# Extra identity products on TensorE in its long waits, in a two-layer vision tower

## The chip, the cores and the metric

The kernel runs on one core of one Trainium2 chip. The metric is the device time of one execution in microseconds. In the text "TensorE" is the matmul engine (PE, with its weight loads as PEld), VectorE is DVE, ScalarE is ACT, GpSimd is POOL, and SyncE (SP) issues most of the DMAs.

## What is computed

Eight images of 3 x 256 x 256 go through two transformer layers; an image's 256 rows are its tokens, each 256 wide. Cut to what matters:

```python
h = tok(x)                         # grey image, 3x3 edge filters, |.| summed and halved
h = h + attn0(layernorm(h))        # 16 heads of 16, softmax over 256 keys, projection
h = h + ternary(layernorm(h))      # product with a ternary 256x256 weight
h = h + attn1(layernorm(h))        # exp features (64 a head), linear attention, projection
h = h + ffn(layernorm(h))          # gate and up to 704, silu, down; inputs, hidden values
                                   # and weights rounded to int8 steps, with ONE scale over all tokens
```

The extra products of the change compute nothing that is read.

## The kernel before

There are two blocks, one behind the other, with a barrier of all engines between them. In each block every engine runs its own list of instructions in order, and semaphores tie the lists together.

**Block 1** (`per_image_layers`) does everything up to the second attention, image by image, in a software pipeline written out by hand. Each engine has a function `step(i)`; in TensorE's (L1252) the step works on image i (queries and keys of layer 0, row scores), i-1 (softmax attention, ternary product, queries and keys of layer 1) and i-2 (features and linear attention), and on the edges of image i+1. `run_steps` (L78) writes the first and last steps out and runs the middle ones in a hardware loop, so `first(b)` is true only in a step that is written out. What matters here of TensorE's list:

- `conv` (L1032): edge products of an image, from columns that a DMA writes and reads back (`columns_in`).
- `turn_tokens` (L1049): turns the normalised tokens; then `queries_keys` (L1056) and `value_product` (L1078).
- `row_scores` (L1091): eight groups of score products, alternately into two PSUM buffers. They need the "stack", the three bf16 parts of queries and keys which 12 DMAs copy into place (`stack_in`), issued by SyncE in `stack_part` (L381). VectorE reduces each group to its row maxima (`score_max`, L696).
- `turn_max` (L1082) turns these maxima, a DMA appends them to the queries, and `column_scores` (L1119) make the scores again, transposed, for ScalarE's exponential (L913).
- Layer 1: `features` (L1145), `key_values` (L1171), `query_features` (L1159), `linear_heads` (L1195), `turn_heads` (L1135), `turn_normalised` (L1207), `project` (L1212).

A PSUM place is taken with `fill` (L102), which waits for the reader of what was there before. VectorE also prepares the feed forward weights while it is in image 0's step (`round_weights`, L584), and TensorE turns them ahead of image 1's row scores (`turn_weights`, L1228). GpSimd writes the constants at the start; the last of them is the bf16 identity (`identb`, L508).

**Block 2** (`gated_feed_forward`) takes all tokens in four chunks. A maximum over all tokens is first spread over the partitions by a product (`over_partitions`, L1639), which VectorE's reduction L1505 feeds, and gives the scale with which VectorE rounds the chunks (L1509). TensorE turns them (`turn_input`, L1595) and makes gate and up products (`hidden`, L1612). Then comes a second maximum, over the hidden values (L1574), again through `over_partitions`, and for each chunk rounding on ScalarE and VectorE and the product down (`output`, L1627).

```python
over_partitions(0); turn_input(0); hidden(0, True)
with nc.tensor.Fori(1, CHUNKS) as c: hidden(c)
over_partitions(1)
for c in range(CHUNKS): output(c)
```

Of the kernel before, what the change touches and what calls it, by code (L numbers as in the profile page):

```python
# [27 lines left out]
P = 128  # L28
# [112 lines left out]
def per_image_layers(nc, x, scharr, w0, b0, wp0, bp0, wt, w1, b1, wp1, bp1, pm, clip_x, clip_d, wg, wu, wd,  # L141
                     hall, xall, ident, identb, ones, small, stat, wT, wdT, scale, dcols, sig, xmaxs):

    with ExitStack() as ctx:
# [870 lines left out]
        def _(pe):  # L1015
# [6 lines left out]
            def fill(name, i, reader, per, count, lag):  # L1022
                return buffers[PLACE[name]].fill(pe, i, reader, per, count, lag)

            def turn(src, dst):

                for c in range(KC):
                    for t in range(T):
                        last = tr(dst[:, c * S + t * P:c * S + (t + 1) * P], src[:, t, c * P:(c + 1) * P], ident[:])  # L1029
                return last  # L1030

            def conv(i, k, o):  # L1032

                b, edges = i + k, place("edges")
                if o == 0:
                    fill("edges", i, edge_abs, 1, 1, -k)
                    pe.wait_ge(columns_in, b * N_COLS + N_COLS)
                    if first(b):
                        pe.wait_ge(taps_in, N_TAPS)  # L1040
                        pe.wait_ge(bands, BANDS)
                for n in range(STRIPS):
                    q, t = n % 4, n // 4
                    last = mm(edges[STRIP * q:STRIP * (q + 1), o, t * D:(t + 1) * D], wconv[:, o, :], columns[0:CONV_ROWS, n, :],  # L1044
                              start=True, stop=True)
                if o == 1:
                    last.then_inc(conv_ps, 1)

            def turn_tokens(i, k, site):  # L1049
                dst = fill(f"turn{site}", i, xt_done[site], 1, 1, -k)  # L1050
                if first(i + k) and site == 0:
                    pe.wait_ge(consts, N_CONST)
                pe.wait_ge(ln_done[site], (i + k) * 2 + 2)
# [28 lines left out]
            def turn_max(i, k, L):  # L1082
                b = i + k
                fill(f"max{L}", i, mt_done[L], 1, 1, -k)
                pe.wait_ge(msplit[L], b * 4 + 4)
                for t in range(T):
# [4 lines left out]
            def row_scores(i, k, groups):  # L1091

                b = i + k
                if groups[0] == 0:
                    pe.wait_ge(stack_in[0], b * N_STACK[0] + N_STACK[0])
                for g in groups:
                    t = g // 4
                    dst = scores[g % 2].fill(pe, i, smax[0], GROUPS, g + 1, -k)
                    for j in range(4):
                        n = 4 * (g % 4) + j  # L1100
# [18 lines left out]
            def column_scores(i, k, groups):  # L1119

                b = i + k
                if groups[0] == 0:
                    pe.wait_ge(mrow_in[0], b * 16 + 16)
                    if first(b):
                        pe.wait_ge(ones_rows, 2)
                for g in groups:
                    dst = scores[g % 2].fill(pe, i, exp_done, GROUPS, g + 1, -k)
                    for j in range(2):
                        n = 2 * g + j
# [5 lines left out]
            def turn_heads(i, k, L):  # L1135

                heads.fill(pe, i, norm_done[L], 1, 1, -k)
                pe.wait_ge(outt_done[L], i + k + 1)
# [6 lines left out]
            def features(i, k, qk, t):  # L1145

                b = i + k
                if qk == 0 and t == 0:
                    pe.wait_ge(stack_in[1], b * N_STACK[1] + N_STACK[1])
                    if first(b):  # L1150
                        pe.wait_ge(pms_in, N_PMS)
                reader = (smax[1], ksub)[qk]
                dst = scores[t].fill(pe, i, reader, 2, t + 1, -k)
                for n in range(NH):
# [16 lines left out]
            def key_values(i, k):  # L1171
# [3 lines left out]
                dst = fill("kv", i, kvt_done, 1, 1, -k)  # L1175
                pe.wait_ge(v_done[1], b + 1)
                pe.wait_ge(kexp, b * 2 + 2)
                for half in range(2):
# [16 lines left out]
            def linear_heads(i, k):  # L1195

                b = i + k
                heads.fill(pe, i, outt_done[1], 1, 1, -k)
                pe.wait_ge(qexp, b * 2 + 2)
                pe.wait_ge(kv_done, b * 2 + 2)  # L1200
# [6 lines left out]
            def turn_normalised(i, k, L):  # L1207
                dst = fill(f"heads{L}", i, at_done[L], 1, 1, -k)
                pe.wait_ge(norm_done[L], i + k + 1)
                turn(ao, dst).then_inc(at_ps[L], 1)  # L1210
# [125 lines left out]
def gated_feed_forward(nc, hres, xall, ident, identb, small, stat, wT, wdT, scale, dcols, sig, xmaxs, out):  # L1336

    with ExitStack() as ctx:
# [251 lines left out]
        def _(pe):  # L1591
            mm = nc.tensor.matmul
            tr = nc.tensor.transpose

            def turn_input(c):  # L1595
                if c >= 2:
                    pe.wait_ge(xqt_done, c - 1)
                pe.wait_ge(xq_done, c + 1)
                for kc in range(KC):
# [12 lines left out]
            def hidden(c, first=False):  # L1612

                for m in range(MC):
                    if not (first and m < GU):
                        up_read(c, m - GU)
                    if first and m in BETWEEN:
                        turn_input(BETWEEN[m])
                    if m == 0:
                        pe.wait_ge(xqt_done, c + 1)  # L1620
                    for i in range(2):
# [4 lines left out]

            def output(c):  # L1627
                pe.wait_ge(hq_done, c * 2 + 2)
                for j in range(2):
# [9 lines left out]
            def over_partitions(k):  # L1639

                pe.wait_ge(xmax, k + 1)
                mm(down[1][:, 0:P], stat[:, 8 + k:9 + k].to_broadcast([P, P]), ident[:], start=True,  # L1644
                   stop=True).then_inc(all_max_ps, 1)
# [44 lines left out]
```

## Time and profile before

| | us |
|---|---|
| median of 3 runs | 546.36 (543.67 to 546.91) |
| the profiled execution | 545.86 |
| its span, first to last instruction | 544.1 |
| TensorE matmuls busy | 410.8 (75%) |
| TensorE weight loads busy (beside them) | 288.9 (53%) |
| VectorE busy | 392.8 (72%) |
| ScalarE busy | 247.2 (45%) |
| GpSimd busy | 67.9 (12%) |

The span is one execution, taken by the hardware profiler; times in the trace are microseconds from its start. Engines run side by side, so busy shares don't add up.
### The profile page before, as it was taken

How to read it: one execution, taken by the hardware profiler on the slowest of the kernel's cores; microseconds unless marked ns; L12 is line 12 of the kernel's file. 1: busy time of each engine (PE TensorE's matmuls, PEld its weight loads, DVE VectorE, ACT ScalarE, POOL GpSimd, SP SyncE). 2: the span in 40 equal slices, each digit the busy share in tenths (PEclk: the TensorE clock that was granted, in tenths of full speed). 3: DMA queues.
4: the chain of work that ended last, by engine and by line, in shares of the span. 5: the costliest groups of instructions: out<-in, count | busy, mean ns of one | idle time of the engine just before them, and what ended most of it. 6: DMA issues, size and time to landing. Idle time of an engine off the chain costs nothing. (4 is left out here: it accounts for less than half of the span.)

```text
span 544.1 us, 9833 instructions
## 1 busy us (share of the span) xinstructions
PE 410.8 (75%) x3740; PEld 288.9 (53%) x3740; DVE 392.8 (72%) x729; ACT 247.2 (45%) x329; POOL 67.9 (12%) x119
## 2 busy tenths in 40 slices
PE   0374498788799699979979988996995854649644
PEld 0152265556577467757757766774754643323233
DVE  1254896848896988789699798868876274179977
ACT  1130265174357338435734733662472313129684
POOL 6000101100101102011110110101010010003300
PEclk9995589899799999989999998997998985669969
DMA  3648517156225605632560570413050040000003
GB/s 112 172 101 257 185 45 156 58 136 160 82 64 136 176 3 118 161 95 61 134 179 0 137 170 9 98 35 105 1 119 3 1 117 2 1 1 0 0 20 135
DMA packets 45089, 48.23 MB, mean 89 GB/s; under 512 B 5634, under 2 KB 38148, under 8 KB 45060
## 3 DMA queue, kind: packets, MB, share of 16 engines
q1 hardware_dynamic: 45006, 47.78, 33.6%
q8 instruction: 19, 0.31, 0.2%
q14 instruction: 10, 0.08, 0.1%
q10 hardware_dynamic: 54, 0.05, 0.0%
HBM read 18.03 MB, written 4.21 MB: 41 GB/s over the span
## 5 line engine op out<-in xcount | busy, mean ns | idle before, releaser
L700 DVE TENSOR_REDUCE negm<-score 128x4 f32<-128x1024 f32 x64 | 75.8, 1219 | 22.8 <-PE score L1101 22.4
L1101 PE MATMUL score<-ks,qs 96*128 96x256 bf16 x256 | 43.5, 314 | 35.2 <-DMA ks<-parts 29.3
L913 ACT ACTIVATE pt<-score 128x1024 f32<-128x1024 f32 x64 | 62.1, 1026 | 14.8 <-PE score L1131 14.2
L1066 PE MATMUL bank<-xt,wqkv 128*128 128x256 f32 x256 | 65.4, 407 | 1.6 <-ACT xt L884 1.6
L1066 PEld LDWEIGHTS bank<-xt,wqkv 128*128 128x128 f32 x256 | 49.9, 202 | 15.6 <-issue 7.7
L1101 PEld LDWEIGHTS score<-ks,qs 96*128 96x128 bf16 x256 | 24.6, 109 | 52.0 <-DMA ks<-parts 32.8
L530 POOL TENSOR_TENSOR hb<-h,bproj 128x512 f32<-128x512 f32 x16 | 20.3, 1270 | 213.5 <-DVE h L744 133.9
L1131 PE MATMUL score<-qs,ks 99*128 99x256 bf16 x256 | 37.3, 285 | 6.8 <-DMA qs<-mt 5.5
L896 ACT ACTIVATE qkf<-bank,bqk 128x256 f32<-128x256 f32 x64 | 26.7, 467 | 32.8 <-PE bank L1066 32.8
L918 ACT ACTIVATE kp<-kp,small 128x1024 f32<-128x1024 f32 x16 | 18.4, 1149 | 44.3 <-DVE kp L715 44.3
L1074 PE MATMUL bank<-wproj,at 128*128 128x256 f32 x128 | 32.8, 401 | 4.5 <-ACT at L955 4.5
L1115 PE MATMUL heads_out<-pt,va 128*32 128x256 f32 x512 | 35.1, 393 | 0.0
L1131 PEld LDWEIGHTS score<-qs,ks 99*128 99x128 bf16 x256 | 23.4, 101 | 21.3 <-ACT pt L913 6.2
L1044 PE MATMUL heads_out<-columns,wconv 102*32 102x256 f32 x256 | 17.2, 413 | 18.2 <-DMA columns<-padded_gray 18.2
L519 POOL TENSOR_TENSOR vare<-mv,small 128x2 f32<-128x2 f32 x32 | 6.2, 195 | 196.5 <-DVE mv L646 196.5
L1074 PE MATMUL bank<-wqkv,xt 128*128 128x256 f32 x128 | 30.4, 380 | 0.5 <-ACT mt L906 0.5
L884 ACT ACTIVATE xt<-bank 128x512 f32<-128x512 f32 x24 | 14.3, 596 | 35.9 <-PE bank L1029 35.9
L1074 PEld LDWEIGHTS bank<-wproj,at 128*128 128x128 f32 x128 | 24.1, 198 | 8.8 <-ACT at L955 5.9
L708 DVE TENSOR_REDUCE negm<-score 128x16 f32<-128x1024 f32 x16 | 18.9, 1220 | 13.6 <-PE score L1155 13.6
L906 ACT ACTIVATE mt<-bank 48x256 bf16<-48x256 bf16 x16 | 6.0, 377 | 49.2 <-PE bank L1087 49.2
L922 ACT ACTIVATE qp<-score,small 128x1024 f32<-128x1024 f32 x16 | 17.1, 1110 | 23.2 <-PE score L1167 23.2
L1623 PE MATMUL gu<-xqT,ffn_wt 128*128 (+1 forms) x96 | 24.4, 401 | 2.7 <-DVE hid L1542 1.5
(163 smaller groups left out, 787.3 us busy)
## 6 DMA issues: line engine op xcount, KB each, us to landing
qks<-parts SPq DMA_DIRECT2D x48, 256.0 KB, 4.3
xin<-in_x SPq DMA_DIRECT2D x8, 768.0 KB, 5.2
columns<-padded_gray SPq DMA_DIRECT2D x24, 256.0 KB
qs<-parts SPq DMA_DIRECT2D x48, 128.0 KB, 2.4
ks<-parts SPq DMA_DIRECT2D x48, 128.0 KB, 2.5
padded_gray<-gpad SPq DMA_DIRECT2D x8, 258.0 KB, 2.6
out_h<-hall SPq DMA_DIRECT2D x8, 256.0 KB, 2.1
wqkv<-in_L_attn_w_qkv SPq DMA_DIRECT2D x1, 768.0 KB, 6.7
```

Source lines behind the costliest of these rows:

```text
L530: g.tensor_tensor(hb[L][:], h[2 * L][:], bproj[L][:].unsqueeze(1).to_broadcast([P, T, D]), ALU.add).then_inc(hb_done[L], 1)
L700: v.tensor_reduce(negm[0][:, t, n:n + 4], score[g % 2][:, :, :].rearrange("p a (b s) -> p (a b) s", b=2), AX.X, ALU.max, negate=True).then ...
L708: v.tensor_reduce(negm[1][:, t, :], feats[t], AX.X, ALU.max, negate=True).then_inc(smax[1], 1)
L896: a.activation(qkf[L][:, j, :], place(f"{'qk'[qk]}{L}")[:, c * S:(c + 1) * S], ACT.Identity, bias=bqk[L][:, j:j + 1], scale=0.25 if qk == ...
L913: a.activation(pt[:, g % 4].rearrange("p h t s -> p h (t s)"), score[g % 2][:, :, :], ACT.Exp).then_inc(exp_done, 1)
L918: a.activation(kp[:, g, :], kp[:, g, :], ACT.Exp, bias=small[:, 4:5]).then_inc(kexp, 1)
L1066: last = mm(dst[:, c * S:(c + 1) * S], wqkv[L][:, kc, col:col + P], xt[:, kc, :], start=(kc == 0), stop=(kc == KC - 1))
L1074: last = mm(dst[:, t * D:(t + 1) * D], lhs[:, kc, t * P:(t + 1) * P], w[:, kc, :], start=(kc == 0), stop=(kc == KC - 1))
L1101: last = mm(dst[:, j // 2, (j % 2) * S:(j % 2 + 1) * S], qs0[0:STACK, n, t * P:(t + 1) * P], ks0[0:STACK, n, :], start=True, stop=True)
L1115: last = mm(o_slots[VW * j:VW * (j + 1), r, :], va[0][:, kt, 4 * r + j, :], pt[:, g % 4, j % 2, kt, :], start=(kt == 0), stop=(kt == T - 1))
L1131: last = mm(dst[:, j, kt * S:(kt + 1) * S], ks0[0:AUG, n, kt * P:(kt + 1) * P], qs0[0:AUG, n, :], start=True, stop=True)
L1623: last = mm(gu[m % GU][:, i, :], wT[i][:, kc, m * P:(m + 1) * P], xqT[:, c, kc * CTOK:(kc + 1) * CTOK], start=(kc == 0), stop=(kc == KC - 1))
```

## The change

A helper `keep_busy(dst, n)` issues n products of the bf16 identity (128x128) with the identity repeated four times (512 columns) into a PSUM place that is free at that point. It is called, ahead of a wait, at these places:

- image 0: 38 before the edges, 20 before the first turn of tokens, 36 before the row scores, 8 before the turned maxima, 11 before the column scores;
- images 1 to 6: 8 before the row scores;
- image 7: 16 before the row scores, 14 before the second turn of tokens, 18 before the features, 3 before the turned maxima of layer 1, 18 before the key-value products, 4, 4 and 5 before the heads, their turn and the turn of the normalised heads;
- feed forward: 16 before the first maximum's product, 10 before the first turn, 3 before the first gate product, 9 before the second maximum's product (behind a new wait for the last hidden product), and 20, 5, 5, 1 before the products down of the four chunks.

In three functions the wait for a semaphore moves behind the `fill`. The wait for the constants moves from the first turn to the first edges. The core of the diff:

```diff
+            spare = identb[:].unsqueeze(1).to_broadcast([P, 4, P])
+            def keep_busy(dst, n):
+                for _ in range(n):
+                    mm(dst, identb[:], spare, start=True, stop=True)
+            def last_image(b):
+                return isinstance(b, int) and b == IMG - 1
...
                     fill("edges", i, edge_abs, 1, 1, -k)
+                    if first(b):
+                        pe.wait_ge(consts, N_CONST)
+                        keep_busy(edges[:, 0, :], 38)
                     pe.wait_ge(columns_in, b * N_COLS + N_COLS)
...
                 if first(i + k) and site == 0:
-                    pe.wait_ge(consts, N_CONST)
+                    keep_busy(dst[:, :], 20)
+                if last_image(i + k) and site == 1:
+                    keep_busy(dst[:, :], 14)
                 pe.wait_ge(ln_done[site], (i + k) * 2 + 2)
...
+                if first(b) and L == 0:
+                    keep_busy(bank[PLACE["max0"]][:, :], 8)
+                if last_image(b) and L == 1:
+                    keep_busy(bank[PLACE["max1"]][:, :], 3)
                 pe.wait_ge(msplit[L], b * 4 + 4)
...
-                if groups[0] == 0:
-                    pe.wait_ge(stack_in[0], b * N_STACK[0] + N_STACK[0])
                 for g in groups:
                     t = g // 4
                     dst = scores[g % 2].fill(pe, i, smax[0], GROUPS, g + 1, -k)
+                    if g == 0:
+                        if first(b):
+                            keep_busy(dst[:, 0, :], 36)
+                        if last_image(b):
+                            keep_busy(dst[:, 0, :], 16)
+                        if not first(b) and not last_image(b):
+                            keep_busy(dst[:, 0, :], 8)
+                        pe.wait_ge(stack_in[0], b * N_STACK[0] + N_STACK[0])
...
-                if groups[0] == 0:
-                    pe.wait_ge(mrow_in[0], b * 16 + 16)
-                    if first(b):
-                        pe.wait_ge(ones_rows, 2)
                 for g in groups:
                     dst = scores[g % 2].fill(pe, i, exp_done, GROUPS, g + 1, -k)
+                    if g == 0:
+                        if first(b):
+                            keep_busy(dst[:, 0, :], 11)
+                            pe.wait_ge(ones_rows, 2)
+                        pe.wait_ge(mrow_in[0], b * 16 + 16)
...
                 pe.wait_ge(v_done[1], b + 1)
+                if last_image(b):
+                    keep_busy(dst[:, :], 18)
                 pe.wait_ge(kexp, b * 2 + 2)
...
+            def keep_busy(n):
+                for _ in range(n):
+                    mm(gu[2][:, 1, :], identb[:], spare, start=True, stop=True)
...
+                if c == 0:
+                    keep_busy(10)
                 pe.wait_ge(xq_done, c + 1)
...
                     if m == 0:
+                        if first:
+                            keep_busy(3)
                         pe.wait_ge(xqt_done, c + 1)
...
             def output(c):
+                keep_busy((20, 5, 5, 1)[c])
                 pe.wait_ge(hq_done, c * 2 + 2)
...
+                if k == 1:
+                    pe.wait_ge(hid_done, CHUNKS * NDU)
+                keep_busy((16, 9)[k])
                 pe.wait_ge(xmax, k + 1)
```

The places not shown (features, heads, their turns in image 7) have the same form.

## Rows read from the trace of the kernel before

**Rows 1.** TensorE's waits: line waited for, us in total, times, longest.
```profile
PE score L1101 <- DMA ks<-parts: 29.3, 8, 9.2
```
**Rows 2.** Stretches, first row score to first layer-1 query product, images 2 to 7.
```profile
core 0: us, PE busy (x) PEld busy (x) DVE busy (x) ACT busy (x) POOL busy (x), PEclk, DMA share, GB/s
138.09:152.63 14.54, 13.86 (x147) 9.82 (x147) 11.63 (x20) 5.90 (x8) 0.88 (x2) 0.80 0.16 53
187.19:200.58 13.39, 12.71 (x146) 9.13 (x147) 10.48 (x18) 5.32 (x8) 0.89 (x2) 0.87 0.19 57
234.18:248.01 13.83, 13.12 (x146) 9.09 (x147) 11.57 (x20) 5.78 (x8) 0.88 (x2) 0.88 0.17 55
281.58:293.98 12.40, 11.68 (x147) 7.86 (x147) 11.57 (x20) 5.70 (x8) 0.89 (x2) 1.00 0.18 62
327.39:341.07 13.68, 12.93 (x146) 9.08 (x147) 11.63 (x20) 5.79 (x8) 0.89 (x2) 0.88 0.00 1
375.06:388.93 13.87, 13.19 (x146) 9.52 (x147) 11.26 (x20) 4.98 (x7) 0.89 (x2) 0.84 0.01 2
```
**Rows 3.** VectorE's timeline, images 0 and 1: start, duration, [idle before, releaser].
```profile
49.06 9.42 DVE L700 TENSOR_REDUCE negm<-score 128x4 f32<-128x1024 f32 x8 [8.04 <-PE score L1101]
...
81.37 0.36 DVE L730 RECIPROCAL rec<-heads_out 128x32 f32<-128x32 f32 x1 [0.52 <-PE heads_out L1141]
...
93.33 4.62 DVE L700 TENSOR_REDUCE negm<-score 128x4 f32<-128x1024 f32 x4 [2.96 <-PE score L1101]
```
**Rows 4.** TensorE's timeline, gate products of the feed forward stage.
```profile
485.18 3.59 PE L1623 MATMUL gu<-xqT,ffn_wt 128*128 128x512 bf16 x8 [1.11 <-ACT xqT L1441]
...
505.54 2.76 PE L1623 MATMUL gu<-xqT,ffn_wt 128*128 x12 [0.23 <-DVE hid L1542]
```
**Rows 5.** TensorE's timeline, images 0 to 2.
```profile
17.88 3.64 PE L1044 MATMUL heads_out<-columns,wconv 102*32 102x256 f32 x32 [17.88 <-DMA columns<-padded_gray]
26.54 1.08 PE L1029 MATMUL bank<-ident,xn_tokens 128*128 128x128 f32 x4 [5.02 <-DVE xn_tokens L652]
28.47 6.75 PE L1066 MATMUL bank<-xt,wqkv 128*128 128x256 f32 x16 [0.84 <-ACT xt L884]
...
36.87 1.93 PE L1044 MATMUL heads_out<-columns,wconv 102*32 102x256 f32 x32
47.99 1.89 PE L1101 MATMUL score<-ks,qs 96*128 96x256 bf16 x8 [9.19 <-DMA ks<-parts]
...
92.68 1.05 PE L1101 MATMUL score<-ks,qs 96*128 96x256 bf16 x8 [0.65 <-DMA ks<-parts]
...
152.63 3.69 PE L1066 MATMUL bank<-xt,wqkv 128*128 128x256 f32 x16
```
**Rows 6.** GpSimd's timeline, the last constant.
```profile
6.14 0.29 POOL L508 CAST identb<-ident 128x128 bf16<-128x128 f32 x1
```
**Rows 7.** TensorE's timeline, layer 1 of image 3 and of the last image.
```profile
283.38 1.10 PE L1184 MATMUL bank<-kp,va 128*32 128x64 f32 x64
...
418.98 1.09 PE L1029 MATMUL bank<-ident,xn 128*128 128x128 f32 x4 [5.03 <-DVE xn L652]
...
455.79 1.93 PE L1184 MATMUL bank<-kp,va 128*32 128x64 f32 x64 [4.74 <-ACT kp L918]
...
461.59 3.48 PE L1203 MATMUL heads_out<-qp,kvd 128*64 128x256 f32 x16 [1.26 <-ACT qp L922]
...
470.69 3.75 PE L1074 MATMUL bank<-wproj,at 128*128 128x256 f32 x8 [0.78 <-ACT at L955]
```
**Rows 8.** The barrier between the blocks: duration in ns, start on TensorE.
```profile
L144 PEldq EVENT_SEMAPHORE  x1: 51/51/51, 479.1 to 479.1; - x1
```
**Rows 9.** TensorE's timeline, the products of the two maxima.
```profile
479.43 0.79 PE L1644 MATMUL down<-ident,stat 128*128 128x128 f32 x2 [4.98 <-DVE stat L1505]
...
516.49 0.80 PE L1644 MATMUL down<-ident,stat 128*128 128x128 f32 x2 [3.94 <-DVE stat L1574]
```
**Rows 10.** VectorE's timeline, its last hidden product.
```profile
513.71 0.74 DVE L1542 SCALAR_TENSOR_TENSOR hid<-gu,ffn_scale_x,act_gate 128x512 f32 x1
```
**Rows 11.** Span and mean granted clock of the core.
```profile
core 0: 544.1 us, clock 0.896
```

More of the change, by code:

```diff
@@ L1135, in turn_heads @@
             def turn_heads(i, k, L):
+                if last_image(i + k) and L == 1:
+                    keep_busy(place("heads1"), 4)
                 heads.fill(pe, i, norm_done[L], 1, 1, -k)
@@ L1147, in features @@
                 b = i + k
+                reader = (smax[1], ksub)[qk]
+                dst = scores[t].fill(pe, i, reader, 2, t + 1, -k)
                 if qk == 0 and t == 0:
+                    if last_image(b):
+                        keep_busy(dst[:, 0, :], 18)
                     pe.wait_ge(stack_in[1], b * N_STACK[1] + N_STACK[1])
@@ L1151, in features @@
                         pe.wait_ge(pms_in, N_PMS)
-                reader = (smax[1], ksub)[qk]
-                dst = scores[t].fill(pe, i, reader, 2, t + 1, -k)
                 for n in range(NH):
@@ L1176, in key_values @@
                 pe.wait_ge(v_done[1], b + 1)
+                if last_image(b):
+                    keep_busy(dst[:, :], 18)
                 pe.wait_ge(kexp, b * 2 + 2)
@@ L1198, in linear_heads @@
                 heads.fill(pe, i, outt_done[1], 1, 1, -k)
+                if last_image(b):
+                    keep_busy(heads_out[:, 0, :], 4)
                 pe.wait_ge(qexp, b * 2 + 2)
@@ L1208, in turn_normalised @@
                 dst = fill(f"heads{L}", i, at_done[L], 1, 1, -k)
+                if last_image(i + k) and L == 1:
+                    keep_busy(dst[:, :], 5)
                 pe.wait_ge(norm_done[L], i + k + 1)
@@ L1593, in _ @@
             tr = nc.tensor.transpose
+            spare = identb[:].unsqueeze(1).to_broadcast([P, 4, P])
+            def keep_busy(n):
+                for _ in range(n):
+                    mm(gu[2][:, 1, :], identb[:], spare, start=True, stop=True)
             def turn_input(c):
```

## The prediction

> **What bounds the kernel now.** I read the page first (TensorE has the largest busy share, VectorE is next, and the clock row dips below full in many slices), then TensorE's list of waits, then its timeline beside the granted clock. The list shows what the change aims at: ahead of an image's row scores TensorE waits for the stacked keys eight times, 29.3 us in all, 9.2 us the longest [rows 1]. What such a wait leaves behind is seen in six stretches of equal work, from the first row score to the first query product of the next layer, for images 2 to 7 [rows 2]. Image 5 ran at clock 1.00 and took 12.40 us; the others, with 0.80 to 0.88, took 14.54, 13.39, 13.83, 13.68 and 13.87 us. So after a wait TensorE often works at 1.2 GHz instead of 2.4, and the loss is on the path: 2.14 + 0.99 + 1.43 + 1.28 + 1.47 = 7.3 us. It is not the bound everywhere: VectorE runs on through image 0's row scores (9.42 us for eight reductions) and has only 0.52 us of idle ahead of 81.37 us [rows 3]. So head start gained on TensorE alone between 48 and 81 us comes to nothing.
>
> **What one extra product costs.** It is a 128x128 stationary against 512 columns, in bf16. The nearest rows are the gate products of the same form [rows 4]: 3.59/8 = 0.449 us each at half clock, 2.76/12 = 0.230 us at full. I use these as the two ends. The Trainium skill, "TensorE: Matmul & The Clock Gate", section "Wait — 56ns, not 53.3ns?", puts consecutive starts N/1.2 GHz apart cold and N/2.4 GHz plus 2.5 ns warm, as an estimate 0.427 and 0.216 us; by it each of the sums below would shrink by some 5%, and none would change sign. From rest, dense work got to full clock some 4 to 5 us later: the eight products at 485.18 us are all slow [rows 4], and 16 query and key records at 28.47 us took 6.75 us, where sixteen at 152.63 us took 3.69 [rows 5]. So a run of products from rest has about 10 slow ones (4.5 us), and the rest fast.
>
> **Head (image 0).** The edge product needs columns that land at 17.88 us. The bf16 identity is ready at 6.14 + 0.29 = 6.43 us [rows 6]. 38 products: 4.5 + 28 x 0.230 = 10.9 us, to 17.4 us, just inside. Then the edge products take 1.93 us (image 1, at 36.87) instead of 3.64: 1.71 off. 20 products, 4.6 us, fit in the 5.02 us before the first turn, which goes from 1.08 to about 0.60: 0.48 off. Queries and keys go from 6.75 to 3.69 us: 3.06 off [all rows 5]. The waits between are on VectorE, ScalarE and DMAs that start when this work ends, so 5.25 us pass on: the stacked keys would land at 47.99 - 5.25 = 42.7 us. But TensorE first does image 1's edge products, whose columns are tied to VectorE and gain only 1.71 us. They landed by 36.87, so now by 35.2 at the latest, and TensorE is free for them from 31.7; I take 33.5, and 35.4 for their end. The 36 products behind them take 8.3 us, to 43.7. The scores wait for their own filler: 1.0 us back. Net 4.3; ends 1 us (clock falls in between, or the DMAs don't move) and 5.3. The first score group at full clock gives VectorE its start 0.45 us sooner. The 8 and 11 ahead of the turned maxima and column scores come after a stretch in which TensorE works about half the time, so they may be slow: 19 products are 4.4 us at full clock and 8.5 at half. I take 0.3 us of loss, ends 0 and 1.7. The faster column scores bring nothing (VectorE, above). Image 1 has a wait of only 0.65 us [rows 5], and VectorE is idle for 2.96 us there (the row at 93.33) [rows 3], thus TensorE is on the path: 8 x 0.230 = 1.84, 1.2 us of delay. Head in all: 4.3 + 0.45 - 0.3 - 1.2 = 3.2 us gained.
>
> **Images 2 to 7.** The remaining waits of [rows 1] are 29.3 - 9.2 - 0.65 = 19.4 us over six, 3.2 on average. 8 products at 0.230 fill 1.84 us, 16 fill 3.7 us of the last one. About 1 us of idle is left. A 0.65 us wait was followed by eight records in 1.05 us, the full rate [rows 5], where those at 47.99 took 1.89. So I expect nearly all six stretches to be like image 5's: of the 7.3 us I take 6.6, ends 2 and 7.3. The loop body grows by eight products; nothing else is queued behind them that was not behind the wait.
>
> **Tail of the last image.** From 418.98 us the work is one chain [rows 7]. Ahead of it 14 products take 3.2 of 5.03 us, 1.8 us stay idle, so half a chance of a fall; full clock would give 1.09 - 0.60, 1.94 - 1.10 and about 1.0 on the ternary product: 2.3 us, I take 1.1. Behind 455.79 us: the key-value products 1.93 to 1.10, two feature groups 0.4 each, the heads 3.48 to about 1.9, the turn 1.09 to 0.60, the projection 3.75 to 1.85 (half of the 3.69 for sixteen): 0.8 + 0.8 + 1.5 + 0.5 + 1.8 = 5.4. The 18 fillers before it need 4.1 us of 4.74 at full clock, but 8.1 when slow. I take 4.9 for the tail, ends 1 and 5.8. The small counts (3 to 5) are shorter than the gaps between those pieces.
>
> **Feed forward stage.** Here the change costs. TensorE's 4.98 us of idle before 479.43 [rows 9] lies before the barrier between the two blocks: its release reaches TensorE at 479.1 [rows 8], and the 16 products are issued in the new block. The maximum that TensorE waits for is there 0.3 us later, at 479.4. So the 16 stand in the path almost whole: from rest 4.5 + 6 x 0.230 = 5.9 us, ending at 485.0 instead of 479.43: 5.6 us lost (ends 3.4 and 6.9: all fast, all slow). Behind them the clock is up: the reduction by product 0.79 to 0.4, the first turn about 0.45, the first eight gate products 3.59 to 1.84 [rows 4, 9], less what VectorE's last rounding takes back: 1.8 us gained, ends 1 and 2.6. At the second maximum the 9 products start after VectorE's last product, 513.71 + 0.74 = 514.45 [rows 10], and need 2.07 us where the wait ends at 516.49 [rows 9]: nothing if fast, 2.0 us if slow after 2 us of idle; I take 0.5. The 20, 5, 5 and 1 ahead of the output products I cost at nothing: VectorE and ScalarE set the pace there; without that cover a slow 20 would be 9 us, from 517.3 to 526.3, some 3 us later than now. Net 5.6 - 1.8 + 0.5 = 4.3 lost.
>
> **Sum.** 3.2 + 6.6 + 1.1 + 4.9 - 4.3 = 11.5 us off the profiled execution's 545.86 (span 544.1 and 1.8 around it): 534.4 us. The median of the runs before is 546.36, 0.5 above that execution, within their spread of 543.67 to 546.91.
>
> **Rivals.** *The clock falls all the same.* About 1 to 2 us of idle is left in each wait, and in image 3 the fall came with the scores already running (its first eight took the full rate). Then the middle and half the tail gain little: 534.4 + 4.6 + 2.5 = 541.5 us. For it: five falls in six waits that were not much longer. Against: none after the short one. Chance 0.20.
> *The 16 at the block's entry are cheap:* all fast, because the clock holds over the barrier, with the whole gain behind them: 534.4 - 3 = 531.4, with the other terms at their upper ends too, 527. Against: nearly 5 us of idle, and the same gap was followed by slow products. Chance 0.12.
> *The fillers run slow and outlast their waits:* slower than before. The place is every wait after rest; the price 0.449 a product. All slow: 38 take 17.1 from 6.4 us (+5.7), 36 take 16.2 of 9.2 (+7.0), 8 take 3.6, past the middle waits by 0.4 to 2.9 (+5), the last image's 14, 16, 18 and 18 take 29.6 of some 19.5 (+10), 16 at the entry +6.9, 9 and 20 +5: some 40 us and no gain, 586 us. It decides from the point where some 40 of the products on the path stay slow, as 40 x 0.22 = 9 us with their followers slow eats the 11.5 gained. Against: dense gate products do get to full clock. Such a case in part gives 549 us. Chance 0.06.
> *It does not act:* small gains cancel small delays, 545 us. Chance 0.05.
> *All throttled time comes back.* The mean granted clock of the execution was 0.896 [rows 11], so 0.104 x 544.1 = 56.6 us of full-clock time were withheld; were all of it on the path, 489 us. The Trainium skill, "TensorE: Matmul & The Clock Gate", section "Terms", has the penalty as the throttled time times one minus the ratio, which is this sum. Against it the first stretch of [rows 2]: 0.20 x 14.54 = 2.9 withheld, 2.14 lost, and most of the rest passes in waits. Chance 0.01.
> The forecast: 0.56, its own range 530 to 538.5.
>
> **Range and chances.** The measurement tells about 1% of this kernel's time from no change, 5.5 us: below 540.9 is faster. The forecast and the cheap entry lie there (0.68), the last rival too (0.01), and some half of the falling clock: 0.80 in all. Within 1%: the other half and the case of no effect, less a little for the part that slips beyond, 0.13. Slower: 0.07. Range 528 to 542: it takes in the forecast, nearly all of the first rival and most of the second.
>
> **What would show it.** Full-rate edge products and queries of image 0 and the scores near 43.5 us; row-score stretches of 12.4 us with clock near 1.00 in all middle images; a tail chain some 5 us shorter; and between barrier and first maximum product some 6 us of fillers that were not there. I am wrong if the clock dips after the filled waits as before, if the fillers at the entry are over before the maximum is, or if the head's gain is lost in the DMAs.

## The result

The changed kernel takes 536.95 us (median of 4 runs, 534.34 to 539.14) beside 545.01 us for the kernel before (4 runs, 543.52 to 546.91). The ratio is 0.9867, with a 95% interval of 0.9832 to 0.9902: some 7 us, or 5 to 9 us, faster (the two medians lie 8.1 us apart). The forecast was 534.4 us in a range of 528 to 542; by the ratio the gain is about six tenths of the forecast 11.5 us. The profiled execution took 536.2 us with a span of 534.4 us, 9.7 us shorter than the span before, and a mean granted clock of 0.968 where it was 0.896 [rows 11].

Where the 9.7 us come from is seen when both spans are cut at the same six points: the first row score of images 0, 1 and 2, image 7's first query product of layer 1, the release of the barrier, and the end. First before, then after; the first number behind the stretch is its length, the third from the end is the granted clock.

```profile
0.00:47.99 47.99, 15.06 (x92) 9.69 (x93) 13.65 (x36) 8.01 (x12) 10.08 (x33) 0.93 0.53 139
47.99:92.68 44.69, 34.93 (x250) 21.07 (x251) 36.55 (x69) 17.63 (x22) 4.38 (x6) 0.73 0.58 163
92.68:138.09 45.41, 36.02 (x316) 25.93 (x316) 33.30 (x56) 19.72 (x31) 5.16 (x8) 0.95 0.45 114
138.09:388.93 250.84, 224.77 (x2284) 166.43 (x2285) 208.47 (x388) 128.07 (x176) 31.19 (x52) 0.95 0.37 94
388.93:479.10 90.17, 59.19 (x571) 43.75 (x570) 46.31 (x98) 31.25 (x41) 6.89 (x12) 0.81 0.16 37
479.10:544.10 65.00, 40.77 (x228) 22.06 (x228) 54.47 (x84) 42.49 (x49) 10.16 (x8) 0.84 0.10 33
```

```profile
0.00:50.09 50.09, 34.90 (x187) 17.13 (x187) 13.74 (x36) 8.02 (x12) 10.13 (x33) 0.90 0.72 184
50.09:94.69 44.60, 37.75 (x279) 22.27 (x277) 35.19 (x69) 18.44 (x25) 4.37 (x6) 0.89 0.45 106
94.69:140.90 46.21, 37.62 (x325) 26.72 (x324) 34.02 (x58) 19.07 (x29) 5.18 (x8) 0.96 0.45 113
140.90:382.79 241.89, 227.52 (x2332) 163.60 (x2333) 207.90 (x387) 127.49 (x176) 31.30 (x52) 1.00 0.39 98
382.79:466.30 83.51, 67.17 (x637) 44.41 (x636) 46.31 (x98) 31.16 (x41) 6.93 (x12) 0.96 0.17 40
466.30:534.40 68.10, 52.89 (x297) 26.99 (x297) 54.36 (x84) 42.51 (x49) 10.20 (x8) 0.97 0.09 31
```

The start up to image 0's row scores is 2.1 us longer, the next two stretches give 0.1 back and take 0.8. The middle images gain 8.95 us and the last image 6.66, and the feed forward stage costs 3.1. The busy time of TensorE is no guide: it grew by 47 us, as the fillers alone are busy for 79.6 us, while all its other work shrank by 32.5.

**The middle images.** These are the stretches of [rows 2] after the change. Clock 1.00 in all six; five are as short as the one good stretch of before (12.40 us) or shorter, and the sixth took 12.55. It is one execution; the experiments below show that a dip can come back in these waits with the same fillers in them.

```profile
140.90:152.93 12.03, 11.35 (x147) 7.96 (x147) 10.89 (x19) 5.53 (x8) 0.89 (x2) 1.00 0.19 62
187.12:199.15 12.03, 11.34 (x146) 7.96 (x147) 11.05 (x19) 5.69 (x8) 0.89 (x2) 1.00 0.20 64
232.71:245.06 12.35, 11.64 (x146) 7.86 (x147) 11.52 (x20) 5.70 (x8) 0.89 (x2) 1.00 0.19 62
278.56:290.96 12.40, 11.69 (x146) 7.84 (x147) 11.57 (x20) 5.70 (x8) 0.89 (x2) 1.00 0.19 63
324.29:336.84 12.55, 11.76 (x146) 7.85 (x147) 11.73 (x20) 5.69 (x8) 0.89 (x2) 1.00 0.00 1
370.58:382.79 12.21, 11.50 (x146) 7.90 (x147) 11.38 (x20) 4.99 (x7) 0.89 (x2) 1.00 0.01 2
```

**The head.** TensorE's timeline, beside [rows 5]. `L1030` is the filler product; the added lines have moved the line numbers of the others (the edge products L1044 to L1057, the row scores L1101 to L1126).

```profile
17.34 1.93 PE L1057 MATMUL heads_out<-columns,wconv 102*32 102x256 f32 x32 [0.99 <-DMA columns<-padded_gray]
19.21 4.49 PE L1030 MATMUL bank<-identb 128*128 128x512 bf16 x20
24.22 0.66 PE L1039 MATMUL bank<-ident,xn_tokens 128*128 128x128 f32 x4 [0.52 <-DVE xn_tokens L652]
25.71 3.69 PE L1081 MATMUL bank<-xt,wqkv 128*128 128x256 f32 x16 [0.84 <-ACT xt L884]
...
37.47 3.64 PE L1057 MATMUL heads_out<-columns,wconv 102*32 102x256 f32 x32 [6.34 <-DMA columns<-padded_gray]
41.04 9.21 PE L1030 MATMUL score<-identb 128*128 128x512 bf16 x36
```

Down to 31.1 us each line is close to what was forecast: edges 1.93, turn 0.66 (0.60 forecast), queries and keys 3.69. Then TensorE waits 6.34 us for image 1's columns, drops to half clock (3.64 us for the same edge products), and runs its 36 fillers behind that, until 50.2 us. The scores, which waited for the stack before, now wait for fillers.

**The last image and the feed forward entry.** Beside [rows 7] and [rows 9]:

```profile
443.25 5.61 PE L1030 MATMUL bank<-identb 128*128 128x512 bf16 x18
448.79 1.10 PE L1216 MATMUL bank<-kp,va 128*32 128x64 f32 x64
...
452.67 1.95 PE L1237 MATMUL heads_out<-qp,kvd 128*64 128x256 f32 x16 [0.24 <-ACT qp L922]
...
459.73 1.97 PE L1089 MATMUL bank<-wproj,at 128*128 128x256 f32 x8 [0.78 <-ACT at L955]
466.44 5.30 PE L1636 MATMUL gu<-identb 128*128 128x512 bf16 x16 [4.75 <-PEq L144]
471.58 0.38 PE L1695 MATMUL down<-ident,stat 128*128 128x128 f32 x2
...
476.51 1.90 PE L1670 MATMUL gu<-xqT,ffn_wt 128*128 128x512 bf16 x8 [0.47 <-ACT xqT L1477]
```

The wait of 4.75 us is still there, ahead of the 16 fillers and not filled by them: it ends with the barrier (`PEq L144`). The product that spreads the maximum starts 5.1 us behind the fillers' start.

### The profile page after: what moved, and what is told of

Its sections match the earlier page's. It is cut to its first block and busy times, and to the rows that moved or that the text cites. A ratio compares the mean times of both kernels' runs of the same rounds, so it can differ in the third digit from the quotient of the medians.

```text
span 534.4 us, 10444 instructions
## 1 busy us (share of the span) xinstructions
PE 457.8 (86%) x4052; PEld 301.1 (56%) x4052; DVE 391.5 (73%) x729; ACT 246.7 (46%) x329; POOL 68.1 (13%) x119
## 5 line engine op out<-in xcount | busy, mean ns | idle before, releaser
L1081 PE MATMUL bank<-xt,wqkv 128*128 128x256 f32 x256 | 62.5, 394 | 1.6 <-ACT xt L884 1.6
L1081 PEld LDWEIGHTS bank<-xt,wqkv 128*128 128x128 f32 x256 | 47.9, 194 | 14.6 <-issue 7.7
L1126 PE MATMUL score<-ks,qs 96*128 96x256 bf16 x256 | 38.6, 284 | 13.7 <-DMA ks<-parts 6.3
L1157 PE MATMUL score<-qs,ks 99*128 99x256 bf16 x256 | 35.7, 276 | 5.1 <-DMA qs<-mt 3.0
L1126 PEld LDWEIGHTS score<-ks,qs 96*128 96x128 bf16 x256 | 22.1, 100 | 28.6 <-DMA ks<-parts 9.2
L1089 PE MATMUL bank<-wproj,at 128*128 128x256 f32 x128 | 31.0, 385 | 4.5 <-ACT at L955 4.5
L1030 PE MATMUL score<-identb 128*128 128x512 bf16 x129 | 30.8, 391 | 0.6 <-DVE kp L715 0.6
L1089 PEld LDWEIGHTS bank<-wproj,at 128*128 128x128 f32 x128 | 23.0, 190 | 8.3 <-ACT at L955 5.7
L1057 PE MATMUL heads_out<-columns,wconv 102*32 102x256 f32 x256 | 17.2, 413 | 9.1 <-DMA columns<-padded_gray 9.1
```

What stands on the lines that cost most here:

```text
L1030: mm(dst, identb[:], spare, start=True, stop=True)
L1081: last = mm(dst[:, c * S:(c + 1) * S], wqkv[L][:, kc, col:col + P], xt[:, kc, :], start=(kc == 0), stop=(kc == KC - 1))
L1089: last = mm(dst[:, t * D:(t + 1) * D], lhs[:, kc, t * P:(t + 1) * P], w[:, kc, :], start=(kc == 0), stop=(kc == KC - 1))
L1126: last = mm(dst[:, j // 2, (j % 2) * S:(j % 2 + 1) * S], qs0[0:STACK, n, t * P:(t + 1) * P], ks0[0:STACK, n, :], start=True, stop=True)
L1157: last = mm(dst[:, j, kt * S:(kt + 1) * S], ks0[0:AUG, n, kt * P:(kt + 1) * P], qs0[0:AUG, n, :], start=True, stop=True)
```

## The experiments

All ratios are to the kernel before, run on the same chip. Every run is the changed kernel with filler counts altered; two of them also have a filler at a new place. "Stretch" means what it means in [rows 2].

**Counts all 0, waits moved as in the change.** In both helpers:

```diff
-                for _ in range(n):
+                for _ in range(0):
```

> All filler counts 0; the moved waits stay. Theory (the gain is TensorE's clock, made by the fillers): as before, 545 us, ratio 0.997 to 1.003, row-score stretches of images 2 to 7 of 13 to 14.5 us with dips of the clock. Rival (the waits behind the fill give part of the gain): 541 us or less, ratio below 0.993.

Measured: ratio 1.0007 (0.998 to 1.0034). The six stretches took 13.58, 13.76, 12.36, 13.56, 13.82 and 14.39 us, and clock 1.00 was in one of them alone. The moved waits change nothing that can be told; the gain is the fillers'.

**Without the 36.**

```diff
-                            keep_busy(dst[:, 0, :], 36)
+                            keep_busy(dst[:, 0, :], 0)
```

> The change without the 36 products before image 0's row scores. Theory (image 1's column DMAs share the DMA engines with the stack, land at 37.5 us, the clock falls, and the 36 then outlast the stack's arrival): row scores of image 0 start at 43 to 44.5 us instead of 50.1, about 5.5 us less than the change, ratio to before 0.974 to 0.980. Rival (the stack itself lands only near 50 us, because the DMA engines stay full until 52 us): row scores still near 49 us, ratio as the change, 0.985 to 0.989.

Measured: 0.9749 (0.9711 to 0.9786), 1.2% better than the change. TensorE's timeline of this run:

```profile
36.27 3.64 PE L1057 MATMUL heads_out<-columns,wconv 102*32 102x256 f32 x32 [4.51 <-DMA columns<-padded_gray]
42.76 1.89 PE L1126 MATMUL score<-ks,qs 96*128 96x256 bf16 x8 [2.85 <-DMA ks<-parts]
```

The stack lands at 42.76 us, 5.2 us before 47.99, as forecast and just ahead of the band of 43 to 44.5 expected here, and the rival falls: the scores start 7.3 us sooner than in the changed kernel. Not all of that is the 36's, as the edges of image 1 also came 1.2 us sooner here; the section on the prediction has pairs of traces with like heads, by which the 36 cost 4.2 to 5.8 us. That the scores start at half clock (1.89) costs 0.4 us in the first group (VectorE starts 1.07 us behind them, 0.64 at full clock); then VectorE sets the pace with 1.2 us a group.

The 1.2% is that of the ratio. This profiled execution took 535.20 us, the slowest of its six, and its span is only 1.0 us shorter than the changed kernel's: of the 7.3 us 6.7 are left at image 1's scores and 1.6 at image 7's query product. Two of its six stretches dip (13.45 us behind a wait with 2.17 us left idle, 13.46 behind 1.77), with the same 8 and 16 fillers in those waits as in the changed kernel.

**Without the 16 at the entry of the feed forward block.**

```diff
-                keep_busy((16, 9)[k])
+                keep_busy((0, 9)[k])
```

> The change without the 16 products at the entry of the feed forward block. Theory (they stand in the path, 5.1 us, since the barrier ends the wait): the first maximum's product 0.2 us behind the barrier; the next 10 run slow, 4.4 us in a wait of 2.8, and gate products are partly slow: net 3 us less than the change, ratio 0.979 to 0.984. Rival (the slow clock behind costs as much as they do): within 1 us of the change.

Measured: 0.9767 (0.9731 to 0.9802), a little more than expected; the 16 did stand in the path, and the rival falls.

```profile
466.13 0.79 PE L1695 MATMUL down<-ident,stat 128*128 128x128 f32 x2 [4.98 <-DVE stat L1541]
466.71 4.43 PE L1636 MATMUL gu<-identb 128*128 128x512 bf16 x10
...
472.93 1.67 PE L1670 MATMUL gu<-xqT,ffn_wt 128*128 128x512 bf16 x7 [0.69 <-ACT xqT L1477]
```

From the release of the barrier (465.8) to the first gate product are 7.1 us, and 10.2 in the changed kernel (466.3 to 476.5). So the trace puts the price at 3.1 us, and the ratios at 1.0% or 5.4 us, with an uncertainty of over 2 us. The 10 fillers are all slow here (0.443 each) and pass their wait by about 1.2 us, yet they bring the gate products to full clock.

**Only the 8 of images 1 to 6 and the 16 of image 7.** All other counts, of the feed forward stage too, are 0:

```diff
-                        keep_busy(edges[:, 0, :], 38)
+                        keep_busy(edges[:, 0, :], 0)
...
-                keep_busy((20, 5, 5, 1)[c])
+                keep_busy(0)
...
-                keep_busy((16, 9)[k])
+                keep_busy(0)
```

> Only the 8 before the row scores of images 1 to 6 and the 16 of image 7. Theory: image 1 pays 1.2 us, images 2 to 7 gain 7 to 8: 6 us off, ratio 0.986 to 0.990, stretches of 12.0 to 12.5 us at clock 1.00. Rival (full clock there needs the clock kept up from the head on): dips remain, ratio 0.994 to 1.000.

Measured: 0.9908 (0.9872 to 0.9943), a little short of the expected band but within its interval. The six stretches took 12.45, 12.02, 12.41, 12.42, 12.57 and 12.44 us, all at clock 1.00, after a head that ran slow as before. So the fillers in those waits do it without those of the head, and the rival falls. The first and the worst of them:

```profile
137.92:150.37 12.45, 11.65 (x146) 7.82 (x147) 11.62 (x20) 5.72 (x8) 0.89 (x2) 1.00 0.19 63
...
321.62:334.19 12.57, 11.78 (x147) 7.86 (x147) 11.74 (x20) 5.70 (x8) 0.88 (x2) 1.00 0.00 1
```

**Only 3 instead of 8 (and instead of 16),** in the kernel of the last paragraph.

```diff
-                            keep_busy(dst[:, 0, :], 16)
+                            keep_busy(dst[:, 0, :], 3)
...
-                            keep_busy(dst[:, 0, :], 8)
+                            keep_busy(dst[:, 0, :], 3)
```

> Only 3 products before the row scores of images 1 to 7, nothing elsewhere. Theory (what counts is how much of the wait stays idle, here some 2 us): dips of the clock stay in three or more of images 2 to 7, stretches of 13 to 14 us there, and no delay in image 1: ratio 0.994 to 1.000. Rival (any work in the wait keeps the clock up): stretches near 12.4 us in all, ratio 0.985 to 0.990.

Measured: 0.9994 (0.997 to 1.0019). Five of six stretches dip, though TensorE did some work in each wait:

```profile
133.11 0.82 PE L1030 MATMUL score<-identb 128*128 128x512 bf16 x3
135.85 1.18 PE L1126 MATMUL score<-ks,qs 96*128 96x256 bf16 x8 [1.93 <-DMA ks<-parts]
```

```profile
135.85:149.69 13.84, 13.03 (x146) 9.03 (x147) 11.52 (x20) 5.79 (x8) 0.89 (x2) 0.88 0.18 56
...
278.46:290.87 12.41, 11.69 (x147) 7.87 (x147) 11.58 (x20) 5.70 (x8) 0.89 (x2) 1.00 0.19 63
```

With 1.93 us left idle the clock fell, and with 1.97 us, in the image whose stretch is the second line, it held. Some work in the wait is not enough by itself; at this size the two outcomes lie side by side. Nor do eight products always keep the clock: in the runs without the 36, without the 16, without the last image's fillers, and with 18 ahead of the barrier, the stretch of image 2 dips with its eight in place. One of them, of the run without the last image's fillers, behind 1.67 us left idle, where the changed kernel had 1.66 and held:

```profile
137.10:150.55 13.45, 12.77 (x147) 9.20 (x147) 10.87 (x19) 5.51 (x8) 0.89 (x2) 0.87 0.17 56
```

**Only the head (38, 20, 8, 11), without the 36.** All other counts are 0:

```diff
-                    keep_busy(dst[:, :], 14)
+                    keep_busy(dst[:, :], 0)
...
-                            keep_busy(dst[:, 0, :], 36)
+                            keep_busy(dst[:, 0, :], 0)
...
-                            keep_busy(dst[:, 0, :], 8)
+                            keep_busy(dst[:, 0, :], 0)
...
-                keep_busy((16, 9)[k])
+                keep_busy(0)
```

> Of the change only image 0's 38, 20, 8 and 11, without the 36. Theory: all of the head's gain and nothing of the rest: row scores of image 0 at 43 us, 5 us before those of before (47.99), and image 1's about 4.5 us earlier: ratio 0.989 to 0.993. Rival (a start gained at the head is given back at weight loads and DMAs by image 1): ratio 0.997 to 1.001.

Measured: 0.9939 (0.991 to 0.9968), in between, just outside the expected band. The rival of "all given back" falls; the size of what stays is known only to 1.7 to 4.9 us.

```profile
42.39 1.82 PE L1126 MATMUL score<-ks,qs 96*128 96x256 bf16 x8 [3.03 <-DMA ks<-parts]
```

Beside the trace with all counts 0, this one starts image 0's scores 4.5 us sooner (42.39 against 46.85), image 1's 4.5 (86.87 against 91.32), image 2's 3.0 (133.70 against 136.69), and its span is 3.1 us shorter. So a third of the head's gain is given back between the scores of images 1 and 2, where the wait for the stack grew from 2.94 to 4.10 us, and the rest stays to the end.

**20 fillers moved ahead of image 1's columns, 8 left of the 36.**

```diff
+                    if isinstance(b, int) and b == 1:
+                        keep_busy(edges[:, 0, :], 20)
                     pe.wait_ge(columns_in, b * N_COLS + N_COLS)
...
-                            keep_busy(dst[:, 0, :], 36)
+                            keep_busy(dst[:, 0, :], 8)
```

> The change, with 20 products ahead of image 1's wait for its columns, and 8 instead of 36 before image 0's row scores. Theory (the long idle of image 0 now lies ahead of the edges, 6.3 us, and the clock fell there): edges of image 1 at 36 to 37.5 us in 1.93 us instead of 3.64, scores near 43 us at full clock; about the same total as without the 36, since VectorE sets the pace behind: ratio 0.972 to 0.977. Rival (the clock, not the late start, is what image 0 pays): 3 us better than without the 36, ratio below 0.970.

Measured: 0.9739 (0.97 to 0.9778), the same as without the 36.

```profile
32.02 4.48 PE L1030 MATMUL heads_out<-identb 128*128 128x512 bf16 x20
38.10 1.93 PE L1059 MATMUL heads_out<-columns,wconv 102*32 102x256 f32 x32 [1.60 <-DMA columns<-padded_gray]
...
44.70 1.54 PE L1128 MATMUL score<-ks,qs 96*128 96x256 bf16 x8 [2.83 <-DMA ks<-parts]
```

The edges do run at full clock (1.93), though they came later than expected, at 38.1; the scores start at 44.70 us and not at 43. So the rival falls: the clock bought there does not bring the 3 us more. The scores start 1.9 us later than without the 36, so this run doesn't show that it brings nothing at all.

**All three out: the 36, image 1's 8 and the entry's 16; 6 instead of 10 before the first turn.**

```diff
-                            keep_busy(dst[:, 0, :], 36)
+                            keep_busy(dst[:, 0, :], 0)
...
-                        if not first(b) and not last_image(b):
+                        if not first(b) and not last_image(b) and not (isinstance(b, int) and b == 1):
...
-                    keep_busy(10)
+                    keep_busy(6)
...
-                keep_busy((16, 9)[k])
+                keep_busy((0, 9)[k])
```

> The change without the 36 of image 0, without the 8 of image 1, without the 16 at the entry of the feed forward block, and with 6 instead of 10 before its first turn. Theory (each of these stood in the path and the prices add): 0.9749 for the first, less 0.8 to 0.9% for the entry, 0.2% for image 1 and 0.1% for the 4 products: ratio to before 0.960 to 0.966, 523 us. Rival (they share one slack, so the gains overlap): no better than the better of the two single removals, 0.972 to 0.976.

Measured: 0.9621 (0.9585 to 0.9656), 523.79 us, the best kernel of the study and 2.5% below the changed one. The two large removals give 1.2 and 1.0% singly; together with the small ones it is 2.5%. Within the intervals the prices add, so they lay in different places of one path.

**18 fillers as TensorE's last work before the barrier**, put into the kernel of the last paragraph, with the 10 restored.

```diff
             run_steps(nc.tensor, step, 2, 1)
+            keep_busy(score[0][:, 0, :], 18)
```

> The three-out kernel with 18 products as the last work of TensorE before the barrier (some 4.1 us in 4.7 to 5.0 us of idle), and 10 again before the first turn of the feed forward block. Theory (the idle that the 16 were meant for lies before the barrier): the barrier opens no later, the first maximum's product and the first gate products run at full clock (0.4 and 1.9 us instead of 0.79 and up to 3.6), 1 to 1.5 us less than the three-out kernel: ratio to before 0.957 to 0.963. Rival (draining them holds the barrier up): the barrier comes later and the ratio is above the three-out kernel's 0.9621.

Measured: 0.9649 (0.9612 to 0.9687): above the expected band, and no gain that can be told from the kernel without them.

```profile
454.51 1.97 PE L1089 MATMUL bank<-wproj,at 128*128 128x256 f32 x8 [0.78 <-ACT at L955]
456.31 4.05 PE L1030 MATMUL score<-identb 128*128 128x512 bf16 x18
461.46 0.49 PE L1696 MATMUL down<-ident,stat 128*128 128x128 f32 x2 [1.10 <-DVE stat L1542]
```

Locally it works: the barrier opens 4.6 us after the projection's end (461.1), as it does without them, the maximum's product takes 0.49 us instead of 0.79, and from the release to the gate products are 5.6 us instead of the 6.2 of the kernel before this one. That is 0.6 us, less than the measurement resolves. My 1 to 1.5 us were too much; the rival's late barrier isn't there either. Nor does it reach the end of this trace: from the release on it takes 64.8 us, beside 64.5 in the kernel before this one. (Its span of 525.9 us beside 521.8 comes mostly from before the barrier: image 0's scores start 1.5 us later, and the stretch of image 2 dips.)

**Without the last image's 14, 18, 3, 18, 4, 4 and 5.**

```diff
-                    keep_busy(dst[:, :], 14)
+                    keep_busy(dst[:, :], 0)
...
-                        keep_busy(dst[:, 0, :], 18)
+                        keep_busy(dst[:, 0, :], 0)
...
-                    keep_busy(dst[:, :], 18)
+                    keep_busy(dst[:, :], 0)
...
-                    keep_busy(dst[:, :], 5)
+                    keep_busy(dst[:, :], 0)
```

> The change without the last image's 14, 18, 3, 18, 4, 4 and 5 (its 16 before the row scores stay). Theory: the tail gives the change 6 to 7 us, so its full loss here: ratio 0.997 to 1.002, key-value products of the last image in 1.93 us. Rival (the tail would warm up by itself from the work around it): ratio within 0.004 of the change.

Measured: 0.9949 (0.9911 to 0.9987), 0.8% above the change, between the two expectations. The trace has the full price: from image 7's query product to the barrier 382.07 to 472.5 = 90.4 us, where the change takes 83.5, and the pieces are the old slow ones.

```profile
448.12 1.93 PE L1216 MATMUL bank<-kp,va 128*32 128x64 f32 x64 [4.74 <-ACT kp L918]
...
453.92 3.68 PE L1237 MATMUL heads_out<-qp,kvd 128*64 128x256 f32 x16 [1.26 <-ACT qp L922]
...
464.10 3.75 PE L1089 MATMUL bank<-wproj,at 128*128 128x256 f32 x8 [0.78 <-ACT at L955]
```

6.9 us by this trace and 4.5 us by the ratios, whose intervals lie just apart (0.9902 and 0.9911): the tail has a share, and both its trace and the kernel before put it near 7 us, while the ratios allow less. Both expectations missed; the interval reaches into the theory's band and not into the rival's, which falls.

## Why the prediction was right in direction and too large

| step | forecast | traces, before to after |
|---|---|---|
| head, to image 1's row scores | -3.2 us | +2.0 |
| images 1 to 7, to image 7's query product | -6.6 | -8.15 |
| tail of the last image, to the barrier | -6.0 | -6.7 |
| feed forward stage | +4.3 | +3.1 |
| sum | -11.5 | -9.7 (by the ratio about -7) |

The total came out 2.5 us from the forecast (1.8 us in the traces), in part by luck: the head missed by 5.2 us, and the other three steps by 3.4 us the other way.

**The head is the step that failed**, by 5.2 us. (At image 0's scores, 50.09 us instead of 43.7, it is 6.4; the stretch behind them was 1.1 us cheaper than forecast.) What I said of image 0's own chain held: 5.25 us were to pass on to the stack, and it lands at 42.76 us without the 36, where 42.7 was forecast (42.39 to 42.80 in three traces; 44.31 and 44.70 in two whose image write was slow, see below). What failed is the sentence before the 36: "I take 33.5, and 35.4 for their end". Image 1's columns landed at 37.47 us. I had let them move with VectorE and had no row for their landing, only the bound 36.87. SyncE's queue shows what happened. Before, then after:

```profile
27.75 0.38 SPq L358 DMA_DIRECT2D padded_gray<-gpad  x1
30.24 1.31 SPq L367 DMA_DIRECT2D columns<-padded_gray  x3
31.60 0.65 SPq L333 DMA_DIRECT2D columns<-padded_gray  x2
```

```profile
25.61 0.38 SPq L358 DMA_DIRECT2D padded_gray<-gpad  x1
29.69 1.31 SPq L367 DMA_DIRECT2D columns<-padded_gray  x3
31.05 0.65 SPq L333 DMA_DIRECT2D columns<-padded_gray  x2
31.75 1.99 SPq L374 DMA_DIRECT2D qs<-parts  x3
```

The write of the padded image was issued 2.1 us sooner, but the reads that wait for it only 0.55 us sooner: the write took 4.1 us from issue instead of 2.5. From the end of the last read's issue (31.7) to TensorE's start are 5.8 us more, with the stack's copies issued right behind. Eight traces have this head. In four the write took 4.1 us (the changed kernel, without the 16, 20 ahead of the edges, 18 ahead of the barrier) and image 1's edges start at 37.47, 37.59, 38.10 and 37.85 us; in the other four it took 2.4 to 2.6 us and they start at 36.27, 35.51, 35.86 and 35.73. Even those are 2 us or more later than my number, so the 33.5 was wrong in all of them. It had no row behind it, and the three variants with the old head show why it was too early: there TensorE does wait for these columns, which land 4.7 us after the end of the last read's issue. Counted from 32.25 us in the kernel before that is 36.9, so my bound of 36.87 was the landing itself. With the stack's copies close behind, the same stretch took 5.1 to 5.8 us, up to 1.1 us more; that the copies are the cause is likely, and no run moved them alone.

The wait that this made, 4 to 6.3 us, then cost the clock and put the 36 into the path: 3.64 instead of 1.93 us of edges and 9.21 instead of 8.3 us of fillers. That the 36 are the price was shown by taking them out. Among traces whose write took equally long the scores start at 47.02 us with them (without the last image's fillers) and at 42.39 and 42.80 without (head only, all three out), or at 50.09 and 48.84 with them (the change, without the 16) and at 44.31 without (18 ahead of the barrier): 4.2 to 5.8 us. So my own sign of being wrong, that "the head's gain is lost in the DMAs", came true in half: the DMAs were late, and the fillers counted for an earlier landing took the rest. Why the write takes now 2.5 and now 4.1 us stays open.

One reading behind the fillers' sum was off. Of full clock "some 4 to 5 us later" the gate products are a fair example; the 6.75 us of the sixteen query and key records [rows 5] are close to twice 3.69, so nearly all of them were slow, for some 6 us. The sum itself did no harm: the 38 took 9.85 to 11.23 us in the eight traces, where 10.9 was forecast.

**The middle** had the right mechanism and too small a size: 8.1 us in the six stretches alone (81.71 before, 73.57 after), where I had 7.3 at most, and 8.95 from image 2's scores to image 7's query product. Five stretches came out at or below image 5's old 12.40, which I had taken as the floor. Image 1's eight fillers were priced at 1.2 us. The stretch from image 0's to image 1's scores took 45.21 us with them and 44.74 without (without the 36, and all three out), so 0.5 us in that pair; a third trace, with 18 ahead of the barrier and without the eight, took 43.67, so the pair bounds it poorly.

**The tail**: I gave the 14 products half a chance and took 1.1 of 2.3 us; the clock held, and the whole gain came (from image 7's query product to its layer-1 projection 49.64 us before, 47.46 after). The other pieces measured as forecast: 1.10, 1.95, 0.66 and 1.97 us [rows 7 for before]. The 18 before the key-value products began at a mixed clock (5.61 us instead of 4.1) and overran their wait by a little; so the risk named there was real.

**The entry** went nearly as forecast: the 16 took 5.1 us (forecast 5.9), the maximum's product 0.38 instead of 0.79 us behind them. From release to gate products it cost 10.2 - 6.1 = 4.1 us. The second maximum's nine fillers took 2.12 us at full clock and cost next to nothing. The 20, 5, 5 and 1 were forecast at nothing, and from the second maximum's product to the end it is 27.6 us before and 27.3 after. "Cheap at the entry" is refuted.

**The other rivals.** "The clock falls all the same" was right in kind and not in size: it did not happen in the changed kernel's trace, though it does in variants, and not only where the waits hold fewer fillers. Counting the eight traces with 8 fillers (16 in image 7) in these waits, 6 of 48 stretches dip, in four of the traces. Only one of the changed kernel's executions is traced, and its six clean stretches are in part luck; a dip costs 1.0 to 1.4 us. Over images 2 to 7 in the traces of the variants, nine of eleven stretches behind a wait with 1.67 to 2.32 us left idle show it, and 1.66 us is what the changed kernel's longest such wait left; of those behind 1.66 us or less, none. "Fillers outlast their waits" was the mechanism that counted, at two places, 36 and 16 products, which together took back some 2.2% of 3.5%.

The rule that takes the whole throttled time for loss, from the Trainium skill ("TensorE: Matmul & The Clock Gate", section "Terms"), can now be weighed better. The changed kernel withholds 0.032 x 534.4 = 17.1 us of full-clock time, 39.5 us less than before [rows 11], and is 9.7 us shorter. So the rule's sum was four times the gain. Part of that is the price of fillers that stood in the path: with the three removed the clock is 0.965 and the span 521.8 us, so 18.3 us are withheld, 38.3 less than before, for 22.3 us gained, 1.7 times. What is left of the difference would be clock withheld in waits, where it costs nothing; no run measures that by itself.

## What to carry to other kernels

A filler belongs in a wait only as far as the wait will last after the change: size it by what the wait ends with (a DMA, a barrier), not by the idle of the old trace, and take it out again to see whether it stands in the path. A wait behind a barrier has its idle before the barrier, where an instruction of the next block can't fill it. And before warming an engine ask who sets the pace behind it: image 0's scores gained 0.4 us from a full clock and image 1's edges nothing that could be measured, while the serial chain of the last image gained all of it.

## What I had not expected of the hardware

- Three products instead of eight (0.82 us of a 2.7 us wait) don't keep the clock, with five of six stretches dipping. Eight (1.9 us) did in all six of the like run and in 42 of 48 over all traces that have them. Between the two like runs the time differs by 0.9%.
- Traces whose head differs at most in where waits stand differ by 2 us there: image 0's scores start at 47.99 in the kernel before, and at 46.85, 46.21 and 45.92 us in the variants without fillers in the head. The profile on which I based the head's sum was the slowest of the four.
- The DMA of 258 KB that writes image 1's padded image takes 2.4 to 4.1 us from its issue to the issue of its reader, in eight traces with the same head: four within 2.4 to 2.6, four within 4.08 to 4.12 us, none between.
